# A cross-attention and quantised feed-forward kernel: the attention's division moved to GpSimd, the output product moved ahead, the down weights prepared later

### What does this kernel compute?

```python
x = x + attention(layernorm(x), ctx, Wq, bq, Wk, bk, Wv, bv, Wo, bo)   # softmax(q k / 4) v

def _act_fake_quant(x, clip_factor):
    scale = sigmoid(clip_factor) * max(abs(x)) / QMAX      # over all 32 batches
    return clip(round(x / scale), -QMAX - 1.0, QMAX) * scale

def _weight_fake_quant(w):
    scale = max(abs(w), axis=1, keepdims=True) / QMAX
    return clip(round(w / scale), -QMAX - 1.0, QMAX) * scale

z = _act_fake_quant(layernorm(x), clip_x)
gate = z @ _weight_fake_quant(w_gate).T
up = z @ _weight_fake_quant(w_up).T
h = _act_fake_quant(silu(gate) * up, clip_down)
x = x + h @ _weight_fake_quant(w_down).T
```

### What was edited?

The multiplication by the reciprocal of the softmax's sum (`attn`) goes from VectorE to GpSimd, at the end of GpSimd's step; VectorE's steps are reordered around it, with the residual addition ahead of the heads and the turn back of the heads last. On TensorE the output product stands ahead of the weighting of the values; ScalarE empties the queries before the keys. The first batch's first normalisation and the last batch's second one are done on VectorE. The preparation of the down weights moves into the gate stage. ScalarE loads its exponential table without awaiting the vectors, and the query weights are loaded ahead of the vectors. The numbers of filling products change.

```diff
 # SBUF: wd_f, wd_i, wd_q move from phase_a to phase_b; semaphore dve_attn becomes pool_attn
-            keep_busy(BANK_A, ones[:, :], vaug[0][:, :, :].rearrange("p h d -> p (h d)"), 3)
+            keep_busy(BANK_A, ones[:, :], vaug[0][:, :, :].rearrange("p h d -> p (h d)"), 2)
...
 # TensorE, step
                 project_values(b)
-                if b.i is None and B <= b.c < B + 3:
+                project_out(b)
+                if b.i is None and B <= b.c < B + 2:
                     turn_weights(2 * (b.c - B) + 1)
                 weigh(b)
                 turn_rows(b)
-                if b.i is None and B <= b.c < B + 3:
+                if b.i is None and B <= b.c < B + 2:
                     turn_weights(2 * (b.c - B))
-                project_out(b)
...
-                if b.i is None and b.c == B + 2:
-                    spread_down_scale()
...
-            eng.wait_ge(s["act_wT"], len(WEIGHT_CHUNKS))
-            keep_busy_between(BANK_A, 4)
+            keep_busy_between(BANK_A, wg_q, 8)
             spread_max(eng, 0)
-            keep_busy_between(BANK_A, 8)
+            keep_busy_between(BANK_A, wg_q, 6)
...
             turn_x(0)
+            eng.wait_ge(s["act_wT"], 4)
             for g in range(NG):
                 eng.wait_ge(s["dve_xqT"], g + 1)
+                if g == 2:
+                    eng.wait_ge(s["act_silu5"], 1)
+                    turn_weights(4)
+                    eng.wait_ge(s["dve_hs"], 1)
+                    turn_weights(5)
                 for m in range(M6):
+                    if (g, m) == (2, 5):
+                        eng.wait_ge(s["act_wT"], 6)
                     gate_up(g, m)
...
-            keep_busy_between(BANK_C, 16)
+            keep_busy_between(BANK_C, wgT, 10)
+            eng.wait_ge(s["dve_hs"], NG // 2)
+            spread_down_scale()
+            keep_busy_between(BANK_C, wgT, 5)
             spread_max(eng, 2)
...
 # ScalarE, start (wq is loaded ahead of vectors)
-            eng.wait_ge(s["vectors_in"], 16)
+            eng.wait_ge(s["pool_init"], NINIT)
+            eng.activation(small[:, 9:10], eps_sb[:, :], ACT.Exp)
             eng.dma_start(wv[:, 0, :], Wv[0:P, :]).then_inc(s["wv_in"], 16)
             eng.dma_start(wv[0:CK2 + 1, 1, :], Wv[P:CK + 1, :]).then_inc(s["wv_in"], 16)
-            eng.wait_ge(s["pool_init"], NINIT)
-            eng.activation(clip_exp[:, :], clip_sb[:, :], ACT.Exp, scale=-1.0).then_inc(s["act_misc"], 1)
...
 # ScalarE, steps; then the gate stage
-                if b.i is None and b.c == B + 1:
-                    scale_weights(2)
-                if b.i is None and b.c == B + 2:
-                    copy_weights(5)
-                    copy_weights(4)
                 step(b)
...
+                if b.i is None and b.c == 2:
+                    eng.activation(clip_exp[:, :], clip_sb[:, :], ACT.Exp, scale=-1.0).then_inc(s["act_misc"], 1)
...
                 silu(g, 4)
+                if g == 0:
+                    scale_weights(2)
+                if g == 2:
+                    copy_weights(4)
+                    copy_weights(5)
...
 # GpSimd, step
                     eng.tensor_tensor(n.of(X), n.of(X), bo_sb[:, :, :], ALU.add).then_inc(s["pool_bo"], 1)
+                if (b - 1).there():
+                    last = b - 1
+                    wait(eng, s["dve_rc"], last.count())
+                    wait(eng, s["dve_at"], (last - 1).count())
+                    inv = rc[:, :].rearrange("p (h o) -> p h o", o=1).broadcast_to([P, H, D])
+                    eng.tensor_tensor(attn[:, :, :], o32[:, :, 0:D], inv, ALU.mult).then_inc(s["pool_attn"], 1)
...
 # VectorE, heads and step
-            def turn_heads(b):
-                m = b - 1
+            def turn_heads(m):
...
                 eng.reciprocal(rc[:, :], o32[:, :, D]).then_inc(s["dve_rc"], 1)
-                wait(eng, s["dve_rc"], m.count())
-                inv = rc[:, :].rearrange("p (h o) -> p h o", o=1).broadcast_to([P, H, D])
-                eng.tensor_tensor(attn[:, :, :], o32[:, :, 0:D], inv, ALU.mult).then_inc(s["dve_attn"], 1)
-                wait(eng, s["dve_attn"], m.count())
+
+            def turn_back(m):
+                if not m.there():
+                    return
+                wait(eng, s["pool_attn"], m.count())
                 wait(eng, s["pe_wo"], (m - 1).count())
                 eng.transpose(attnT[:, :, :].rearrange("p k t -> p (k t)"),
                               attn[:, :, :].rearrange("p h d -> p (h d)")).then_inc(s["dve_at"], 1)
+
+            def normalise(to, rows, mv, rstd, finished):
+                eng.tensor_scalar(to, rows, mv[:, 0:1], rstd[:, 0:1], ALU.subtract, ALU.mult) \
+                   .then_inc(s[finished], 1)
...
                     eng.bn_aggr(mv1[(n - 1).par][:, :], stats1[:, :]).then_inc(s["dve_mv1"], 1)
+                    if n.i is None and n.c == 1:
+                        eng.wait_ge(s["pool_rs1"], 1)
+                        normalise(xh[0][:, :], X[:, 0, :], mv1[0], rstd1, "xh_done")
...
-                if b.i is None and b.c == B:
-                    eng.wait_ge(s["wd_in"], 32)
-                    weight_scale(2, wd_f[:, :, :])
...
-                turn_heads(b)
...
+                turn_heads(b - 1)
...
                     eng.bn_stats(stats2[:, :].rearrange("p (o c) -> p o c", o=1), m.of(X)).then_inc(s["dve_st2"], 1)
+                if n.there():
+                    eng.bn_stats(stats1[:, :].rearrange("p (o c) -> p o c", o=1), n.of(X)).then_inc(s["dve_st1"], 1)
+                turn_back(b - 1)
+                if b.i is None and b.c == B + 2:
+                    eng.wait_ge(s["pool_rs2"], B)
+                    normalise(Z[:, B - 1, :], X[:, B - 1, :], mv2[(B - 1) % 2], rstd2, "z_done")
...
 # VectorE, gate stage: maximum and scale of w_down around clip_x and copy_xT of the first group,
 # the diagonals behind group 0, the cast behind group 1
+                if g == 1:
+                    whole_weights(2)
```

More of the change, by code:

```diff
@@ L218, in sbb @@
                 return phase_b.enter_context(nc.sbuf_tensor(name, shape, dt))
+            wd_f = sbb("wd_f", [P, KC, M6 * P])
+            wd_i = sbb("wd_i", [P, KC, M6 * P], I16)
+            wd_q = sbb("wd_q", [P, KC, M6 * P], BF16)
             xs16 = [sbb(f"xs16{k}", [P, G, C], I16) for k in range(2)]
@@ L262, in xattn_ffn, with turned @@
         WEIGHT_CHUNKS = [[(kind, m) for m in ms] for kind in range(3) for ms in ((0, 1, 2, 3), (4, 5))]
-        WEIGHTS_IN_TURN = (1, 0, 3, 2, 5, 4)
+        WEIGHTS_IN_TURN = (1, 0, 3, 2, 4, 5)
+        def turned(n):
+            return (ps_t[n % 2][:, :] if n >= 4 else ps_s[:, 1 + n % 2, :]).bitcast(BF16)
         GP = [(1, 3, 4)] * (NG - 1) + [(1, 3)]
@@ L427, in turn_rows @@
                 tenant(b, "XT", "D")
-                wait(eng, s["pool_xh"], n.count())
+                wait(eng, s["xh_done"], n.count())
                 for c in range(KC):
@@ L489, in turn_weights @@
                 eng.wait_ge(s["dve_wq"], kind + 1)
-                bank = ps_s[:, 1 + n % 2, :].bitcast(BF16)
-                eng.wait_ge(s["dve_sub"], 2 * B)
-                if n >= 2:
+                bank = turned(n)
+                if kind < 2:
+                    eng.wait_ge(s["dve_sub"], 2 * B)
+                if n in (2, 3):
                     eng.wait_ge(s["act_wT"], WEIGHTS_IN_TURN.index(n - 2) + 1)
@@ L503, in spread_down_scale @@
                 eng.wait_ge(s["dve_wscale"], 4)
-                eng.wait_ge(s["dve_sub"], 2 * B)
                 for k in range(KC):
-                    mm = eng.matmul(ps_o[:, k * P:(k + 1) * P], ones[:, :], down_diag[:, k, :],
+                    mm = eng.matmul(ps_t[1][:, k * P:(k + 1) * P], ones[:, :], down_diag[:, k, :],
                                     start=True, stop=True)
@@ L641, in step @@
                 if n.there():
+                    wait(eng, s["pe_q"], n.count())
+                    if n.i is None and n.c == 0:
+                        eng.wait_ge(s["vectors_in"], 16)
+                    wait(eng, s["pe_s"], (n - 2).count())
+                    for k in range(KC):
+                        act = eng.activation(qT[n.par][:, k, :], BANK_B[:, k * P:(k + 1) * P], ACT.Identity,
+                                             bias=bq_sb[:, k:k + 1])
+                    act.then_inc(s["act_q"], 1)
+                if n.there():
                     wait(eng, s["pe_k"], n.count())
@@ L647, in step @@
                            .then_inc(s["act_km"], 1)
[L648 to L655, removed]
                 if b.i is None and B <= b.c < B + 2:
@@ L687, in copy_weights @@
                 chunks = len(WEIGHT_CHUNKS[n])
-                src = ps_s[:, 1 + n % 2, :].bitcast(BF16)[:, 0:chunks * C]
+                src = turned(n)[:, 0:chunks * C]
                 if kind == 2:
@@ L775, in step @@
                 n, m = b + 3, b - 3
+                own_n = n.there() and (n.i is not None or n.c > 0)
+                own_m = m.there() and (m.i is not None or m.c < B - 1)
```

(36 more changed lines are left out.)

31 lines of the change are left out of this document (14 added, 17 removed).

### What does the profiler show before the change?

One profiled execution on the slowest core, in us unless ns is written; L12 is line 12 of the kernel. 1 busy time (PEld: TensorE's weight loads), 2 busy tenths in 40 slices (PEclk: granted clock), 3 DMA queues, 4 the chain that ended last, 5 costly groups with the idle time before them and its releaser, 6 DMA issues.

```text
span 393.5 us, 10304 instructions
## 1 busy us (share of the span) xinstructions
PE 354.6 (90%) x3410; PEld 259.8 (66%) x3416; DVE 352.0 (89%) x614; ACT 284.4 (72%) x528; POOL 187.3 (48%) x330
## 2 busy tenths in 40 slices
PE   6998899999999999999999999999658989896995
PEld 2786677878877878778788787786534434333553
DVE  2599999999999999999999999999754899996996
ACT  1588877677776777776777767786746988866990
POOL 6522446664456654566544665413241656550332
PEclk9999999999999999999999999999888999999998
DMA  7910000110001100011000000000000000000344
GB/s 214 265 36 27 26 25 26 31 37 23 23 23 33 37 23 23 23 30 40 23 23 23 23 22 13 11 12 2 2 0 2 1 1 2 1 0 2 107 162 160
DMA packets 19715, 15.32 MB, mean 39 GB/s; under 512 B 2410, under 2 KB 19436, under 8 KB 19692
## 3 DMA queue, kind: packets, MB, share of 16 engines
q1 hardware_dynamic: 18688, 14.16, 12.0%
q10 hardware_dynamic: 1004, 0.86, 0.8%
HBM read 10.82 MB, written 4.19 MB: 38 GB/s over the span
## 4 chain that ended last, share of the span: by engine, by line
DVE 57%; issue 19%; PE 10%; ACT 6%; DMA 2%; DVEq 2%; POOL 1%; ACTq 1%; SPq 0%
DVE mx L839 17%; DVE sp L854 10%; DVE o L886 5%; DVE attn L891 4%; DVE HMAX L1009 3%; PE ps_g L566 2%; DVE stats L941 2%; DVE rc L888 2%; ACT h L756 2%; DVE X L930 1%; PE ps_g L363 1%; PE ps_s L575 1%; DVE stats L932 1%; DMA out<-y 1%; DVEq L87 1%
## 5 line engine op out<-in xcount | busy, mean ns | idle before, releaser
L625 ACT ACTIVATE pT<-ps_g 128x512 f32<-128x512 f32 x128 | 69.5, 594 | 42.4 <-PE ps_g L467 42.2
L467 PE MATMUL ps_g<-consts_sb,sp 128*128 128x128 f32 x512 | 68.4, 276 | 13.3 <-DVE X L930 13.1
L467 PEld LDWEIGHTS ps_g<-consts_sb,sp 128*128 128x128 f32 x512 | 57.2, 141 | 30.1 <-DVE X L930 25.0
L854 DVE SCALAR_TENSOR_TENSOR sp<-ps_s,mc 128x1024 f32<-128x1024 f32 x64 | 75.4, 1219 | 1.1
L839 DVE TENSOR_REDUCE mx<-ps_s 128x16 f32<-128x2048 f32 x32 | 72.8, 2276 | 3.6 <-PE ps_s L455 3.2
L631 ACT ACTIVATE pT<-pT 128x1024 f32<-128x1024 f32 x64 | 67.7, 1057 | 2.0
L778 POOL TENSOR_TENSOR vareps<-mv,eps_sb 128x1 f32<-128x1 f32 x32 | 6.1, 192 | 115.7 <-DVE mv L905 115.7
L818 POOL TENSOR_TENSOR Hb<-Hb,upc 128x512 f32<-128x512 f32 x23 | 29.9, 1314 | 29.9 <-ACT upc L726 29.9
L455 PE MATMUL ps_s<-km,qT 32*128 32x256 f32 x512 | 36.7, 400 | 0.5 <-ACT qT L653 0.3
L482 PE MATMUL ps_g<-pT,vaug 128*32 128x128 f32 x1024 | 35.3, 279 | 1.7 <-ACT pT L631 1.7
L409 PE MATMUL ps_g<-xhT,wq 128*128 128x128 f32 x256 | 34.0, 276 | 1.1 <-ACT pT L625 1.1
(11 more groups left out here) (132 smaller groups left out, 732.7 us busy)
## 6 DMA issues: line engine op xcount, KB each, us to landing
X<-in_x SPq DMA_DIRECT2D x32, 128.0 KB, 2.1
out<-y SPq DMA_DIRECT2D x16, 256.0 KB, 2.4
ctx<-in_ctxT SPq DMA_DIRECT2D x32, 64.0 KB, 1.8
ctx<-in_ctxT SPq DMA_DIRECT2D x32, 32.0 KB, 2.0
wd_f<-in_w_down SPq DMA_DIRECT2D x1, 704.0 KB, 4.5
wg_f<-in_w_gate SPq DMA_DIRECT2D x1, 640.0 KB, 4.7
wu_f<-in_w_up SPq DMA_DIRECT2D x1, 640.0 KB, 6.6
wq<-in_Wq ACTq DMA_DIRECT2D x1, 256.0 KB, 4.7
```

Source lines behind the costliest of these rows:

```text
L467: mm = eng.transpose(bank[:, j * P:(j + 1) * P], sp[:, w, j * P:(j + 1) * P], ident[:, :])
L625: eng.activation(pT[:, w, :], bank[:, :], ACT.Relu, scale=-1.0).then_inc(s["act_neg"], 1)
L854: eng.scalar_tensor_tensor(out=sp[:, ws, :].rearrange("p w (j t) -> p (w j) t", j=4), in0=ps_s[:, ws, :].rearrange("p w (j t) -> p (w j) t ...
```

### What were the times without the change?

| | |
|---|---|
| time, median of 3 (lowest to highest) | 397.74 us (397.39 to 399.1) |
| the profiled execution's own time; its span | 395.26 us; 393.5 us |
| busy over the span: TensorE, VectorE, ScalarE, GpSimd | 354.6, 352.0, 284.4, 187.3 us |
| busy in 20 to 240 us: TensorE, VectorE, ScalarE, GpSimd | 208.35, 213.50, 166.74, 114.88 us |
| granted TensorE clock, 20 to 270 us; 270 to 285 us; 285 to 352 us | 1.00; 0.89; 0.95 of full speed |
| VectorE per batch: row maximum; two subtractions; `o`; `rc`; `attn`; `attnT` (mean of one) | 2.276; 2 x 1.219; 0.706; 0.253; 0.490; 0.445 us |
| GpSimd, 128 x 256: bias addition (mean), subtraction, multiplication by a column | 0.877, 0.61, 0.61 us |
| `w_down` in the last steps: maximum, scaling and diagonals on VectorE; cast on VectorE | 279.00 to 281.86 us; 0.76 us |
| `w_down`: scaling on ScalarE; 12 transposes on TensorE; two copies on ScalarE | 1.76; 0.84; 1.50 us |

### What happened to the run time?

The edit cost 1.1% of the run time.

The changed kernel takes 402.14 us (median of 4 runs, 401.1 to 403.39) against 397.56 us before: ratio 1.011, 95% interval 1.007 to 1.016. Run once more beside other kernels on another chip it took 402.65 us against 394.19 us, ratio 1.022 (1.018 to 1.026). The changed kernel's own times agree; it is the kernel before that took 3.4 us less in the second, and why is open. (A ratio can differ by up to 0.005 from the quotient of the two medians printed beside it.)

What follows compares the result with a forecast made beforehand. VectorE was taken to bound attention, then the loop through GpSimd at about 8.1 us a batch. Start, attention, down weights and gate stage summed as 397.7 - 1.3 - 2 - 5 + 3 = 392.4 us; predicted 392.5, range 386.5 to 400.5.

Steps and rivals of the forecast that it cites:

- the same work returns on busy engines: +3 us: Gate stage: the moved down-weight preparation adds 1.76 + 1.50 us on ScalarE, +3 us in all.
- VectorE's release: Attention: taking the division's multiplication from VectorE, busy 213.5 of 220 us, frees about 0.5 us a batch.
- GpSimd's loop: Attention: row maximum, statistics, GpSimd's step, multiplication, VectorE's second transpose, next row maximum; 8.2 to 8.5 us.
- TensorE could follow down to 7.8 us: Attention: TensorE, busy 208.35 of 220 us, could follow a freed VectorE down to some 7.8 us a batch.
- The sum: Attention, loop through GpSimd: 2.44 + 4.63 + 0.6 to 0.9 + 0.5 = 8.2 to 8.5 us.
- the guess behind it: Attention: about 8.1 us a batch expected, as GpSimd's addition may shorten by 0.2 us; -1.5 us over 28 batches.
- the lower end of the guess: Attention: GpSimd's multiplication of 256 elements was put at 0.6 to 0.9 us.
- The named way to slower: Attention: GpSimd takes 1.2 us for sixteen short strided rows, loop 8.6 us, time 409 us; slower had chance 0.20.
- one step of 8.16 us: Attention before the change: one batch from one row maximum to the next, 147.56 - 139.40 = 8.16 us.
- The ends: Stretches outside the attention batches, said to carry the gain: start -1.3 us, way into gate stage -5, gate stage +3.
- 5 for the down weights alone: Between attention and gate stage: 2.41 us wait for the spread maximum and 2.9 us of VectorE scaling go, -5 us.
- forecast 1.3: Start: the first projection's 1.45 us wait for ScalarE's copy, behind the table load, shrinks; -1.3 us.

### Why was the prediction wrong?

It forecast 392.5 us, faster; measured were 402.1 us, slower by 1.1% (by 2.2% on another chip). In the profiled executions attention and gate stage make the miss: they took 5.5 and 7.1 us more than forecast.

**The main cause is the gate stage.** It went from 56.76 to 66.83 us, where the prediction had +3 us. With the whole preparation of the down weights put back to where it was, the kernel took 394.5 us beside 402.65 us of the changed one on the same chip, and its gate stage 56.74 us. The step that failed was to price the moved work by its durations ("the same work returns on busy engines: +3 us"). Most of that work is cheap there: with only the twelve transposes and ScalarE's two copies of them placed behind the gate stage, all else of the move kept, the gate stage took 58.25 us, 1.5 us more than before. The other 8.6 us come from where the transposes (0.84 us) and the copies (1.50 us) stood in the gate stage. The transposes stand at the head of the third group in TensorE's program order and need the cast, which stands behind all of VectorE's second group. TensorE had run ahead of VectorE, and here it was stopped until VectorE had caught up: 4.25 us of idle TensorE, and with it 5.95 us of idle ScalarE, which works on its products. Then came some 2 us of slow products behind the stop (an estimate: the transposes took 1.44 instead of 0.84 us, and four pairs of products followed each other by 0.85 instead of 0.43 us), and a second wait of 2.43 us for the copies. None of that is in the durations; the waits are in the semaphores of the diff, read beside the order of the engine that signals them. The cast was only the last of several things awaited: with the cast alone moved forward, the gate stage of the one profiled execution still took 62.38 us, and the timed runs, ratio 1.013, show no clear gain.

**The second cause is the output product.** The prediction let VectorE's release and GpSimd's loop decide attention (8.1 us a batch, 2 us less in all), and said that TensorE could follow down to 7.8 us. That the same change moves the output product ahead of the weighting of the values it put at nothing, without a reason. There TensorE waits for ScalarE: 0.26 us in nearly every step for the copy of the turned rows, which the product used to cover, and 0.25 us in every second step for the queries. So TensorE sets the pace at 8.35 us. Attention took 3.45 us more than before, and 1.5 to 2.5 us more in four further profiled executions with the same attention steps. With the product put back and nothing else, a batch took 8.02 us, attention 10.1 us less than in the changed kernel, and the whole kernel as long as the one before (ratio 1.000).

**GpSimd's loop was nearly right, but it did not set the pace.** The sum had it at 8.2 to 8.5 us, and the guess behind it at 8.1 us; with the output product back it measured 8.02 us, and the second transpose started 0.02 us behind the multiplication. The multiplication took 0.62 us, the lower end of the guess. The named way to slower, 1.2 us for short strided rows, a price that no row of the trace before gave, did not happen. With the product ahead the loop had 0.4 us to spare: a second multiplication of 0.62 us added 0.25 us a batch.

**The period was misread.** The prediction took it from one step of 8.16 us. Steps alternate, 8.17 and 8.42 us, and a batch took 8.295 us on average. So 8.35 us is 0.05 us a batch more than before, not 0.2.

**The ends came near, in part by luck.** The way into the gate stage became 6.40 us shorter, where the forecast had 5 for the down weights alone. Putting only the weights back cost 3.44 us of it. Putting only the output product back cost 2.15 us: in the last steps, which turn no rows, the product ahead is a gain, and the forecast did not count it. The first row maximum came 0.77 us earlier (forecast 1.3): the keys' first product started 2.15 us earlier, but ScalarE now empties the queries first, and TensorE waited 1.45 us for the keys.

Either cause undone alone brought the kernel level with the one before or slightly ahead (ratio 1.000 with the output product back, 0.994 with the transposes and copies behind the gate stage); both undone gave 0.980, and with GpSimd's multiplication ahead of its addition, three filling products and the output product ahead only behind the last batch as well, 380.28 us against 393.68 us, 0.963.

### What carries over to other kernels?

Work moved within an engine's program order is priced not by its duration alone but by what it makes wait: here the same twelve transposes and two copies cost 8.6 us at the head of a group and nothing behind the last one. So read, for each moved instruction, which semaphore it awaits and how far behind the signalling engine runs at that point; put it where both engines are idle anyway, here between the last SiLU and the second maximum. When a bottleneck is relieved, price every reordering of the next engine in the same diff, and ask of each moved product whose latency it used to cover. Measure a period over many steps, not over one.

### What did the runs show that was not expected?

- **TensorE slows after a stop.** Up to the stop of 4.25 us in the gate stage the granted clock was 1.00, the upper of its two levels (2.4 GHz); in the 8 us around the stop's end its mean was 0.57, and from 314 to 318 us it was 0.50, the lower level (1.2 GHz). Columns: stretch, busy us and count of TensorE, its weight loads, VectorE, ScalarE and GpSimd, granted clock, DMA share, GB/s.

```profile
300.00:312.00 12.00, 8.51 (x41) 3.27 (x40) 10.19 (x16) 10.32 (x17) 6.81 (x6) 1.00 0.00 1
312.00:320.00 8.00, 5.84 (x30) 3.61 (x32) 3.39 (x7) 2.55 (x4) 0.45 (x1) 0.57 0.00 0
```

  Pairs of products took 1.06 us there instead of 0.59 us. The Trainium skill's page "TensorE: Matmul & The Clock Gate" (What's actually happening) names the same two levels, the lower one for an engine that has been idle; the trace agrees.

- **The start is not the same in each execution.** With two filling products the first row maximum came between 12.5 and 15.7 us in ten profiled executions; with three, in four executions of four kernels, between 12.6 and 13.6 us. (Two of the four have the old start, in which ScalarE loads its table later.) In the seven that came later than 14 us the first products of the keys or the first scores took longer, as here with the weights turned behind the gate stage (0.80 us, 0.49 us in the changed kernel's own profile), though the granted clock reads 1.00 in both. That the shorter filling is the reason is likely from these traces, but the times do not show it: 386.29 us with two, 385.93 us with three.

```profile
7.61 0.80 PE L397 MATMUL ps_g<-ctx,wk 128*128 128x128 f32 x2 [0.52 <-ACT xhT L681]
```

- **VectorE and GpSimd hold each other up, and the one that starts second waits.** The same multiplication took 0.42 us on VectorE with GpSimd idle. Wherever it began beside a running GpSimd instruction, in 26 batches of the kernel before and 26 of the changed kernel with the multiplication back on VectorE, it ended 0.27 to 0.30 us behind the end of that instruction, whether it had begun 0.1 or 0.7 us ahead of that end. Two rows of the kernel with the multiplication back on VectorE:

```profile
142.77 0.73 POOL L837 TENSOR_TENSOR X<-X,vectors_sb 128x256 f32 x1
142.84 0.94 DVE L919 TENSOR_TENSOR attn<-o,rc 128x256 f32<-128x256 f32 x1
```

  The addition starts first and keeps its 0.73 us, ending at 143.50 us; the multiplication takes 0.94 us and ends at 143.78 us. In the kernel before the addition starts second: the multiplication takes 0.47 us and the addition 0.91 us, ending 0.59 us behind it. The Trainium skill's "GPSIMD Engine Reference" (Key points) says that the two share their SBUF interfaces and that VectorE instructions with two SBUF inputs contend; the trace agrees, and shows besides that the loss falls on the second.
